# Scan's entry of a hybrid block: C loaded in two parts, and block 1 projected ahead of B and C

### What is the reference?

```
x_inner = x @ x_proj_w.T                      # 256 -> 512 channels
xc = silu(causal_conv4(x_inner) + conv_b)
B = x @ B_proj_w.T ; C = x @ C_proj_w.T       # 256 -> 16 states
delta = softplus(x @ dt_proj_w.T + dt_proj_b)
h = exp(delta * A) * h + delta * B * xc       # for each token, 512 channels x 16 states
y = sum over states of h * C, + D * xc
out = y @ out_proj_w.T
```

### Which lines change?

SyncE's order of transfers, the projections' order on TensorE, and the place of B's and C's copies on ScalarE change. C's spread comes in two parts, the first quad and then the other three, with a semaphore each; block 1's dt is stored between them. In the second half both parts are issued one after the other. No arithmetic changes.

```diff
-            def spread_c(half):
+            def spread_c(half, quads):
...
                 for s in range(QS):
-                    sp.dma_start(cq[s * GC:(s + 1) * GC, :, cols],
-                                 by_state[s:s + 1, :, cols].to_broadcast([GC, QUADS, HALF])).then_inc(c_loaded, 16)
+                    sp.dma_start(cq[s * GC:(s + 1) * GC, quads, cols],
+                                 by_state[s:s + 1, quads, cols].to_broadcast([GC, quads.stop - quads.start, HALF]))\
+                        .then_inc(c_loaded[min(quads.start, 1)], 16)
...
+            first, rest = slice(0, 1), slice(1, QUADS)
             store_dt(0)
             store_c(0)
             spread_dt(0)
-            spread_c(0)
+            spread_c(0, first)
+            store_dt(1)
+            spread_c(0, rest)
             for i in range(1, 4):
-                store_dt(i)
+                if i > 1:
+                    store_dt(i)
                 spread_dt(i)
             store_c(1)
-            spread_c(1)
+            spread_c(1, first)
+            spread_c(1, rest)
...
# GpSimd, weigh(n)
-                if n % (2 * UNITS) == 0:
-                    pool.wait_ge(c_loaded, 16 * QS * (n // (2 * UNITS) + 1))
+                if n % (2 * UNITS) in (0, GU):
+                    pool.wait_ge(c_loaded[n % (2 * UNITS) // GU], 16 * QS * (n // (2 * UNITS) + 1))
...
# ScalarE, copy_c(m)
-                if m % (2 * QUADS) == 0:
-                    act.wait_ge(c_loaded, 16 * QS * (m // (2 * QUADS) + 1))
+                if m % (2 * QUADS) < 2:
+                    act.wait_ge(c_loaded[m % (2 * QUADS)], 16 * QS * (m // (2 * QUADS) + 1))
...
# ScalarE, ahead of the steps
             for part in range(3):
                 sigmoid(0, part)
-            stage_bc(0)
             tap0(1)
             for part in range(2):
                 softplus(1, part)
+            stage_bc(0)
             act.wait_ge(norm.transposed, 2 * CB)
             keep_turned(0)
...
# TensorE, ahead of the steps
             pe.wait_ge(xnT_ready, CB)
-            project_b(0)
-            project_c(0)
             for b in range(CB):
                 project_x(1, b)
             for b in range(CB):
                 project_dt(1, b)
+            project_b(0)
+            project_c(0)
             for i in range(2):
                 turn(i)
```

More of the change, by code:

```diff
@@ L1030, in selective_scan @@
         bc_staged, c_stored = st.sem("bc_staged"), st.sem("c_stored")
-        c_loaded = st.sem("c_loaded")
+        c_loaded = st.sem("c_loaded_first"), st.sem("c_loaded_rest")
         dt_stored = st.sem("dt_stored")
```

### What does the profiler show before the change?

The page is one execution under the profiler, slowest core; times in us unless marked ns, Lnnn a source line. Parts: engine busy times, 40 slices in busy tenths (PEclk is TensorE's granted clock), DMA queues, the critical chain, the costliest instruction groups (busy, mean ns, idle before and its releaser), DMA issues. The chain is left out here.

```text
span 580.5 us, 7030 instructions; the slowest of 8 cores (570.3 to 580.5 us)
## 1 busy us (share of the span) xinstructions
PE 472.0 (81%) x2254; PEld 203.4 (35%) x2268; DVE 441.1 (76%) x529; ACT 374.7 (65%) x746; POOL 238.1 (41%) x231
## 2 busy tenths in 40 slices
PE   2935699999999999879877568788877889795696
PEld 2420022222222222164453334444433455352453
DVE  4639878988989872384465579858999999999553
ACT  1320177778778789604237499959999998884042
POOL 3140100003103000014011567768998999997240
PEclk9985589999999999875766667676888969999769
DMA  8568383031130000000006604423340340000002
GB/s 185 138 182 203 99 213 75 17 73 39 41 74 5 21 19 17 6 0 0 0 1 111 145 2 90 90 6 89 74 91 19 72 91 1 1 2 0 1 0 72
DMA packets 31337, 34.33 MB, mean 59 GB/s; under 512 B 8068, under 2 KB 21621, under 8 KB 31301
## 3 DMA queue, kind: packets, MB, share of 16 engines
q1 hardware_dynamic: 31301, 33.89, 25.9%
HBM read 23.96 MB, written 7.50 MB: 54 GB/s over the span
## 5 line engine op out<-in xcount | busy, mean ns | idle before, releaser
L603 ACT ACTIVATE attn_probs<-attn_p 128x512 f32<-128x512 f32 x256 | 132.5, 624 | 66.4 <-PE attn_p L693 52.2
L517 DVE TENSOR_REDUCE attn_maxima<-attn_p 128x1 f32<-128x1024 f32 x128 | 150.0, 1217 | 26.5 <-PE attn_p L681 24.4
L1125 POOL TENSOR_TENSOR scan_hc<-scan_h,scan_cq 128x512 f32<-128x512 f32 x96 | 121.1, 1273 | 26.0 <-DVE scan_h L1196 19.6
L1505 PE MATMUL scan_in<-const_ident,scan_inT 128*128 128x128 f32 x512 | 92.4, 319 | 44.1 <-DVE scan_h L1196 34.6
L1353 ACT ACTIVATE scan_decay<-scan_dtq,const_a 128x512 f32<-128x512 f32 x128 | 92.0, 719 | 22.2 <-DVE scan_h L1196 14.3
L1505 PEld LDWEIGHTS scan_in<-const_ident,scan_inT 128*128 128x128 f32 x512 | 66.7, 161 | 107.6 <-DVE scan_h L1196 67.9
L1196 DVE TENSOR_TENSOR_SCAN scan_h<-scan_decay,scan_in 128x512 f32<-128x512 f32 x64 | 75.4, 1206 | 6.1 <-PE scan_in L1505 5.6
L1196 DVE TENSOR_TENSOR_SCAN scan_h<-scan_decay,scan_carry,scan_in 128x512 f32<-128x512 f32 x64 | 78.0, 1267 | 0.0
L679 PE MATMUL attn_p<-attn_k,attn_q_lo 64*128 64x512 bf16 x128 | 54.9, 431 | 22.5 <-DVE attn_maxima L517 11.1
L1117 POOL TENSOR_TENSOR scan_inT<-scan_dtxT,scan_bT 128x1024 f32<-128x1024 f32 (+1 forms) x38 | 60.4, 1590 | 25.5 <-ACT scan_dtxT L1331 24.9
L707 PE MATMUL attn_p<-attn_probs,attn_v 128*32 128x512 f32 x512 | 69.0, 611 | 0.9 <-ACT attn_probs L603 0.8
(11 more groups left out here) (187 smaller groups left out, 596.7 us busy)
## 6 DMA issues: line engine op xcount, KB each, us to landing
scan_dtq<-dt_rows SPq DMA_DIRECT2D x32, 256.0 KB, 5.9
qk_parts<-attn_parts SPq DMA_DIRECT2D x16, 256.0 KB
attn_q_lo<-qk_parts SPq DMA_DIRECT2D x24, 128.0 KB, 3.2
attn_q_hi<-qk_parts SPq DMA_DIRECT2D x24, 128.0 KB, 4.0
attn_k<-qk_parts SPq DMA_DIRECT2D x24, 128.0 KB, 6.5
dt_rows<-scan_dt SPq DMA_DIRECT2D x8, 256.0 KB, 2.7
scan_cq<-c_rows SPq DMA_DIRECT2D x8, 256.0 KB, 9.8
const_x<-x SPq DMA_DIRECT2D x2, 512.0 KB, 6.4
```

The source lines that it names most:

```text
L517: nc.vector.tensor_reduce(maxima[i][:, c:c + 1], psM[m % 2][:, :], AX.X, ALU.max, negate=True)\
L603: nc.scalar.activation(probs[s % 2][:, h, :], psT[BANK[GH * s + h]], ACT.Exp, scale=SCALE)\
L1125: nc.gpsimd.tensor_tensor(hc[n % NHC][:, :], h[:, n % NH, :], cq[:, quad_of(n), span_of(chunk_of(n))], ALU.mult).then_inc(pool_weighed, 1)
L1505: tr = nc.tensor.transpose(bank(psI, n % NI)[:, t * P:(t + 1) * P], inT[:, m % 2, t, member, :, :].rearrange("p s c -> p (s c)"), const.id ...
```

### How fast was the old version?

| | us |
|---|---|
| time, median of 3 runs (580.64 to 583.3) | 582.15 |
| the profiled execution, its time | 582.27 |
| its span on the slowest core, core 6 | 580.5 |
| spans of the 8 cores | 570.3 to 580.5 |
| TensorE matmul busy | 472.0 (81%) |
| VectorE busy | 441.1 (76%) |
| ScalarE busy | 374.7 (65%) |
| GpSimd busy | 238.1 (41%) |

### What happened to the run time?

About level: a run takes 0.35% more time than it did.

| | before | after |
|---|---|---|
| median of 12 runs each | 582.53 us | 585.12 us |
| ratio, 95% interval | | 1.0035 [1.0018, 1.0052] |
| span of the slowest core in the profiled execution | 580.5 us (core 6) | 583.7 us (core 1) |
| VectorE busy in it | 441.1 us | 443.4 us |
| ScalarE busy in it | 374.7 us | 374.7 us |

The change costs 0.35%, about 2.0 us (0.0035 x 582.5); the ratio compares undisturbed runs alone, while in the experiments further down most runs of every kernel were in a slower state with a lower granted clock (medians of the kernel before 596.96 and 597.0 us there). So the experiments are judged by their traces' offsets within the scan's entry, and their times are weaker evidence. ScalarE has the same work and VectorE nearly so.

The account below looks back on a forecast made before the run. A relay of transfers at the scan's entry, dt stored then spread with C in the same queue, was taken as the bound; the fifth decay's likeliest 1 us delay gave 582.15 + 1 = 583.2 us, range 580.4 to 586.6.

Parts of the forecast that it names:

- the fifth decay sets the end: Scan's entry: the 128 recurrences run in order, so a shift of the fifth decay reaches the end nearly whole.
- the lateness of the first decay is absorbed: Scan's entry: the first decay comes 2.6 us late, which the 6.39 us wait before the fifth decay absorbs.
- the split pays back what it gives: SyncE's queue: block 1's store lands sooner, but the second spread queues behind three quarters of C, some 3 us of bytes.
- the net delay of the fifth decay: Scan's entry: the fifth decay starts at 332 to 336, 0 to 3 us late, likeliest 1 us.
- the saving on the first spread: First dt spread: without the whole C load beside it, it takes 8.1 us instead of 10.6, landing near 321.3.
- its landing at 323 to 325: Block 1's dt store: with a quarter of C ahead it lands perhaps at 323 to 325, formerly 324.50.
- The strongest way to the faster side: Block 1's store lands by 320, second spread starts 4 us early, fifth decay gains about 3 us: 579.2 us; faster 0.12.

### Why the prediction came out as it did

**What it said.** The fifth decay, which waits for block 1's dt to be stored and spread, sets the end. The first dt spread would go out 5 us late behind C's later store. Block 1's store would land somewhat sooner with only a quarter of C ahead of it, but its spread would then queue behind the other three quarters. It gave the fifth decay a delay of 0 to 3 us, likeliest 1, and 583.2 us in all. Measured were 585.12 us, a ratio of 1.0035 [1.0018, 1.0052], about 2.0 us more.

**The main cause, outright.** The swapped projections make C ready late, and the first spread of dt, which needs nothing of C, stands behind C's store in SyncE's program. What the split of C would win is used up by that: with C's load split alone, block 1's dt store let its spread go after 3.35 us instead of 7.40; in the whole change, where the first spread went out at 6.20 us instead of 2.77, after 6.86. What the split costs stays: the other three quarters of C then stand ahead of the second spread, which took 10.42 us instead of 7.61. With only the projections swapped the fifth decay came 27.90 us after block 0's dt store, on the mean of 8 cores; with the whole change 27.92, before 25.98. With only the transfers held back by one wait of SyncE, and every other engine's program as before, it came at 30.58. With the projections still swapped and all of dt ahead of C in the queue it came at 22.39.

**Right: the fifth decay sets the end.** From it to the last recurrence the traced cores took 202.22 us before and 202.42 after, and the mean of 8 cores was 202.05 and 202.20, so its delay reaches the last recurrence whole. That the mean delay, 1.94 us, is so near the 2.0 us of the times is in part luck: the time is that of the slowest core, and on the slowest core of each execution the fifth decay was 3.97 us later and the span 3.2.

**Right: the lateness of the first decay is absorbed.** It came 15.76 us after block 0's store instead of 12.50, 3.26 later where 2.6 were forecast, though by two errors that partly cancel: the spread went out 3.43 us later on the mean of the cores and not 5.1 (4.79 from the one traced core to the other), and it saved nothing of the 2.5 us that it was to save. On the traced core of the kernel after ScalarE still waits 6.04 us for the fifth decay's data, so the first decay's delay did not decide.

**Right: the split pays back what it gives.** About 3 us of C's bytes were forecast ahead of the second spread. In the whole change it took 10.42 us instead of 7.61, 2.81 more. With the split alone, projections as before, the store gained 4.05 us and the spread lost 3.74, and the fifth decay moved by 0.31. With the three quarters of C moved behind that spread in the whole change, it took 8.54.

The Trainium skill, DMA: Bandwidth & Descriptors, "Queues, rings and completion order", says that SyncE owns one ring on each of the 16 DMA engines and that each engine consumes its descriptors in ring order. Taken from that rule, a transfer pays for the bytes issued ahead of it and not for those behind. The traces agree in the larger part: three quarters of C ahead of the spread cost 2.81 us, and behind it at most 0.93 (8.54 less 7.61). Whether the bytes behind are quite free they don't show.

**Mis-sized: the net delay of the fifth decay, forecast as 1 us, measured as 1.94.** The step that fell short is the saving on the first spread. It was given 8.1 us instead of 10.6, by the second spread's duration in an otherwise empty queue. By the landings in the traces the first spread took 9.55 us from its issue on the mean of the cores, and 9.22 before (there two cores' first decays came 1.8 and 2.0 us after the landing, so the decay's own start overstates it). It saved nothing, though only a quarter of C was issued right behind it. So block 1's store, behind it, gained only 0.54 us (6.86 instead of 7.40), 0.87 with its earlier issue, where its landing at 323 to 325 against 324.50 had allowed up to 1.5; and 2.81 less 0.87 is the 1.94. With dt's transfers all ahead of C, so that nothing of C was in the queue while it ran, the same spread took 8.01 us. What holds it at 9.6 here is open: C's small store ahead of it, C's quarter and block 1's store behind it, and the reads of the same stretch of DRAM were not parted.

**The chances.** 0.56 was given to about the same time and 0.32 to slower. The loss is clear of noise but small, 0.35%. The strongest way to the faster side, a store that lands by 320 and gives the spread a start of 4 us, did happen with the split of C alone: there the store was through in 3.35 us on the mean. Even so the fifth decay gained 0.31 us, as the rest of C was ahead of the spread. That way needs the rest of C behind the spread as well.

**What stays open.** By how much time an order with all of dt ahead of C would beat the kernel before was not measured cleanly. For the one tried, the fifth decay came 3.6 us sooner, but the recurrences behind it took 1.5 us longer in the one profiled execution (203.58 instead of 202.05).

### What carries over to other kernels?

In one queue, try the order in which the consumers stall, and not that in which the sources were once ready: when an upstream change makes one source late, look at what stands behind it in the issuing engine's program, waits included. Splitting a load moves bytes out of one transfer's way; before making the split, name the transfer whose way they are then in (here 4.05 us were won and 3.74 paid). And measure a relay by offsets from a common event on every core, for the cores of one execution of the kernel before ranged from 24.21 to 27.32 us where the effect was 1.94.

### What did the runs show of the hardware that was not expected?

Issuing is not free of the backlog. In the kernel before, the four transfers of C's load took SyncE 1.86 to 4.80 us to issue on the 8 cores where they followed the first dt spread at once, and 1.72 or 1.73 us on every core for the same load in the second half, 17 to 20 us behind the spread before it. Core 6 shows both:

```profile
309.97 4.77 SPq L1056 DMA_DIRECT2D scan_cq<-c_rows  x4
...
389.01 1.73 SPq L1056 DMA_DIRECT2D scan_cq<-c_rows  x4
```

With the transfers held back by one wait, SyncE was still issuing C when block 1's dt could have been stored: that store went out 13.16 us after block 0's on the mean instead of 10.97.

A small transfer inherits the queue. C's store of 32 KB let its load go 4.70 us after its issue where the first dt spread, a megabyte, was still in flight (311.15 to 315.85), and 1.97 us after it where only block 1's store stood before it (311.68 to 313.65, with all of dt first). Block 1's store of 256 KB took 2.29 us where the transfers before it were through (the split alone), and 10.54 behind a dt spread and the whole of C (the transfers held back by one wait).
